# Histogram products in one block, or four at a time within the first stage's steps, in a graph network on one core

**Profile.** The page is one execution under the profiler, slowest core; times in us unless marked ns, Lnnn a source line. Parts: engine busy times, 40 slices in busy tenths (PEclk is TensorE's granted clock), DMA queues, the critical chain, the costliest instruction groups (busy, mean ns, idle before and its releaser), DMA issues. The chain is left out here.

```text
span 2817.8 us, 66935 instructions
## 1 busy us (share of the span) xinstructions
PE 2307.7 (82%) x15087; PEld 1765.8 (63%) x15087; DVE 2434.6 (86%) x10654; ACT 1564.6 (56%) x5159; POOL 1691.7 (60%) x1641
## 2 busy tenths in 40 slices
PE   0677776887777888875899999999999969999997
PEld 0555555665555555553777777777777757777775
DVE  7588887999999899998899999999999967877876
ACT  0122222444443444442788888888888845555555
POOL 4777303555555555555466666666666657777775
PEclk9877787989998999997999999999999989999999
DMA  0266664545555555556466666666666545555553
GB/s 28 96 233 229 238 238 159 189 169 176 189 170 184 182 168 176 171 171 123 139 209 205 209 209 207 217 201 216 202 219 208 191 139 147 147 145 145 146 141 81
DMA packets 336731, 494.00 MB, mean 175 GB/s; under 512 B 52893, under 2 KB 248470, under 8 KB 336654
## 3 DMA queue, kind: packets, MB, share of 16 engines
q1 hardware_dynamic: 282062, 391.88, 42.4%
q0 software_dynamic: 54592, 101.31, 13.6%
HBM read 262.65 MB, written 235.32 MB: 177 GB/s over the span
## 5 line engine op out<-in xcount | busy, mean ns | idle before, releaser
L1080 ACT ACTIVATE junk<-bank,neg_off 128x256 bf16<-128x256 f32 (+1 forms) x416 | 219.1, 527 | 341.4 <-PE bank L704 337.3
L615 POOL DMA_INDIRECT ya<-in_edge_attr,trec x216 | 206.1, 954 | 319.0 <-DMA ya_d<-ya 268.4
L615 POOL DMA_INDIRECT xs<-in_x,trec x216 | 272.2, 1260 | 190.5 <-DMA trec<-trec_d 125.0
L701 PE MATMUL bank<-ident,dx 128*128 128x128 f32 x1568 | 257.8, 303 | 115.1 <-DMA dx<-in_x 66.0
L1477 DVE TENSOR_SCALAR ohlo<-iota,lohi,kst 128x128 f16<-128x128 f16 x1248 | 327.9, 331 | 3.8
L1033 ACT ACTIVATE dT<-bank 128x512 f32<-128x512 f32 x196 | 117.1, 597 | 362.6 <-PE bank L701 362.5
L1136 ACT ACTIVATE dx<-ds,nm,rs 128x128 f32<-128x128 f32 x784 | 312.1, 483 | 6.2 <-DVE nm L1624 2.1
L618 POOL DMA_INDIRECT x_d<-ax,last_idx x196 | 234.8, 1198 | 92.0 <-issue 71.1
L615 POOL DMA_INDIRECT xd<-in_x,x_idx x196 | 186.2, 950 | 171.5 <-DVE as L1690 120.7
L701 PEld LDWEIGHTS bank<-ident,dx 128*128 128x128 f32 x1568 | 192.8, 154 | 153.6 <-issue 88.2
L704 PE MATMUL bank<-ohhi,ohlo 128*128 128x196 f16 x1244 | 182.0, 258 | 119.8 <-DVE ohhi L1479 118.6
(11 more groups left out here) (352 smaller groups left out, 6649.6 us busy)
## 6 DMA issues: line engine op xcount, KB each, us to landing
dx<-in_x SPq DMA_DIRECT2D x98, 512.0 KB
x_d<-dx SPq DMA_DIRECT2D x98, 512.0 KB, 2.8
x_nodes<-dx SPq DMA_DIRECT2D x98, 512.0 KB, 3.8
dx<-x_nodes SPq DMA_DIRECT2D x98, 512.0 KB
out<-dx SPq DMA_DIRECT2D x98, 512.0 KB
ya_d<-ya SPq DMA_DIRECT2D x54, 520.0 KB, 4.7
wt<-in_L_gnn_W_rel SPq DMA_DIRECT2D x216, 64.0 KB
prev_r<-prev_d SPq DMA_DIRECT2D x98, 128.0 KB
```

The source lines that it names most:

```text
L615: pool.indirect_dma_start(dst, None, table, bass.IndirectOffsetOnAxis(at, 0)).then_inc(s, 16)
L701: return pe.transpose(ps, rows_, ident[0:n, 0:n])
L1080: act.activation(junk[:, t % 2, 0:width], rank_ps[t % 2][:, 0:width], ACT.Relu, bias=neg_off[:, 0:1], accum_out=rank[b.slot][:, t:t + 1]). ...
```

**Old kernel.**

| what | value |
|---|---|
| time, median of 3 runs | 2822.36 us (2818.17 to 2825.91) |
| the profiled execution: its time, its span | 2819.54 us, 2817.8 us |
| mean granted TensorE clock | 0.939 of full speed |
| TensorE matmul busy | 2307.7 us (82%) |
| VectorE busy | 2434.6 us (86%) |
| ScalarE busy | 1564.6 us (56%) |
| GpSimd busy | 1691.7 us (60%) |
| DMA, mean over the span | 175 GB/s |

**Computes.**

```python
# layer 0: relational graph convolution, mean per relation, 16 relations
seg = dst * 16 + edge_type
agg = segment_sum(x[src], seg) / max(segment_sum(1, seg), 1)
x = layernorm(x + relu(einsum('nri,rio->no', agg, W_rel) + x @ W_root + bias))
# layer 1: messages over the edges, summed by dst, then an update of each node
h = relu(concat([x[src], x[dst], edge_attr]) @ msg_W1 + msg_b1)
aggregated = segment_sum(h @ msg_W2 + msg_b2, dst)
u = relu(concat([x, aggregated]) @ upd_W1 + upd_b1) @ upd_W2 + upd_b2
x = layernorm(x + layer_norm(x + u, gamma, beta))
```

**Modification.** The 392 products no longer stand ahead of the loop. A new function `count_digits` makes those of two columns (four products); each of the 49 steps calls it twice, once after each of its two groups of four transposes. The steps of the first stage are written out on TensorE, where they were a loop of two steps a turn; the other engines keep their loops. GpSimd waits for `h_ps` before its first gather of the second stage.

```diff
@@ gpsimd
             for c in range(EC):
                 put(trec_d, t_i[:, 2, c:c + 1], rec[:, c, :], ROWS - 1, t_put)
 
+            pool.wait_ge(h_ps, 1)
             pool.wait_ge(t_back, 16)
@@ tensor
+            def count_digits(b, some):
+                pe.wait_ge(h_oh, 1)
+                for c in range(4 * b.n + some, 4 * b.n + some + 2):
+                    (more if c else first)(HIST1[0:16, 0:16], parts[0][:, c, :], parts[1][:, c, :])
+                    mm = (more if c else first)(HIST2[0:TOP, 0:16], parts[2][:, c, :], parts[3][:, c, :])
+                if c == EC - 1:
+                    mm.then_inc(h_ps, 1)
+
             def phase0(b):
                 d_transpose(b.back(-1), 0)
+                count_digits(b, 0)
                 d_transpose(b.back(-1), 1)
+                count_digits(b, 2)
                 d_root(b.back(-1), 0)
                 d_root(b.back(-1), 1)
 
             for h in range(2):
                 d_transpose(At(0, 0), h)
             for h in range(2):
                 d_root(At(0, 0), h)
-
-            pe.wait_ge(h_oh, 1)
-            for c in range(EC):
-                (more if c else first)(HIST1[0:16, 0:16], parts[0][:, c, :], parts[1][:, c, :])
-                mm = (more if c else first)(HIST2[0:TOP, 0:16], parts[2][:, c, :], parts[3][:, c, :])
-            mm.then_inc(h_ps, 1)
-            each(pe, N0, 2, 1, phase0)
+            for n in range(N0):
+                phase0(At(0, n))
             pe.wait_ge(h_oh, 2)
             first(HIST1[:, 0:LOW], ones[0:16, :], flat_h[0][0:16, :])
```

**Forecast.** The prediction took TensorE's 10.06 us block to delay the first stage, and TensorE to pace steps at clock 0.50. 2822.4 - 10.1 + 4 gave about 2816 us, range 2808 to 2825 us.

**Effect.** New time over old: 1.0051, so slower.

The change makes the kernel slower: 2835.49 us in the median of 9 runs (2831.38 to 2841.99) against 2822.97 us for the kernel before (9 runs, 2818.17 to 2826.38). The ratio is 1.0051, with a 95% interval from 1.0037 to 1.0064. The forecast was 2816 us.

What follows compares the result with a forecast made beforehand.

Steps and rivals of the forecast that it cites:

- 10.1 us gained: Start of the first stage: without the block of 392 products the whole stage starts about 10.1 us earlier.
- 4 us lost: First stage's steps: the second four products cost 0.3 us on some 13 to 15 steps, about 4 us.
- the first four products of a step: TensorE's steps in the first stage: these fall into a 0.77 us wait for ScalarE's copy.
- The step of the forecast that failed: Second four products, ahead of the root products: 0.3 us with two operand type changes, on 13 to 15 steps.
- The number of steps: First stage: some 13 to 15 steps pay for the second four; VectorE had waited for TensorE 13 times, 7.2 us.
- A smaller term: TensorE's first stage: the written out steps drop its loop, which was counted as nothing.
- The strongest way to the other side: All 49 first-stage steps 0.5 us longer: 24.5 us against 10.1 gained, about 2837 us; slower by over 0.3%: chance 0.08.

**Why the forecast was wrong.**

The forecast was 2816 us, from 10.1 us gained and 4 us lost; the kernel became 12.5 us slower.

The gain was read rightly. The block of 392 products had held up TensorE for 10.06 us, and ScalarE and VectorE behind it, and without it the first reciprocal on VectorE came 11.2 us earlier. Nor is the gain lost behind the stage as a matter of course: with all eight products of a step behind its first four transposes the kernel took 2818.51 us against 2826.94 us before, a ratio of 0.9969 (0.9955 to 0.9984). That the first four products of a step cost nothing was right, too: at the lower clock it is 1.88 us from the first transposes to the second ones in both kernels, since the four stand in TensorE's wait for ScalarE's copy.

**The main cause** of the 12.5 us is the place of the second four products. They stand between the second four transposes and the root products (those with `w_root`, which VectorE waits for), where TensorE has no wait to fill. Moving all eight products from in front of the second transposes to behind them, with the same instructions, turned 2818.51 us into 2840.57 us: 22 us for the place alone. The change has half of them there and lost as much within the noise: its ratio to the kernel before is 1.0051, and 1.0053 with all eight there.

The step of the forecast that failed is the price of these four: "0.3 us for the second four with the two changes of operand type, on some 13 to 15 steps: about 4 us". Both factors were too small.

- The price of one: at the lower clock, 0.50 of full speed, a step of TensorE went from 7.71 to 8.19 us, so 0.48 us. The small products are 16 columns wide, and 8 of them need only 0.2 us by the block's rate; but the four were preceded by 0.33 us of issue, and the weights of the root products, which had been loaded while the transposes still ran, now came behind them: 1.23 us behind the start of the second transposes' weights instead of 0.70 us.
- The number of steps: it was counted from the waits of the kernel before, as if it were fixed. It was not. In the two traces 47 steps took 316.97 us before and 339.13 us after, and steps of over 7.6 us went from 1 to 16. The 12 to 13 waits of before at 0.48 us would explain 6 us of these 22; the rest came from more steps at the lower clock. The granted clock from 116 to 436 us fell from 0.78 to 0.70, and to 0.72 with all eight products behind; it was 0.80 with all eight in front. At full clock the steps stayed at 6.5 us in all kernels, and VectorE waited for no root product in them.

How the two hang together: when TensorE has to wait for the next unit's load, its clock may fall: after the change it was 1.00 from 155 to 160 us and 0.50 from 163 to 200 us, with a wait of 2.52 us for a load in between. The kernel before then had a few steps of 7.0 to 7.8 us and was mostly back at 6.5 us after one or two. After the change TensorE fell behind by more in each such step and stayed there: from 165 to 200 us it was busy 32.69 of 35 us at a clock of 0.50 throughout. The Trainium skill's "TensorE: Matmul & The Clock Gate" (Part 1, the HAM clock gate, and its section on oscillation) says that the lower clock is the default, that activity lifts it and that waits for DMA bring it back. The fall at the wait of 2.52 us agrees with that; the 35 us of 93% busy TensorE at 0.50 do not, if busy is what the profile calls busy. What made the clock come back sooner before, and so late after, was not isolated: a wide product added to each step went with a clock of 0.75, but its ratio to the kernel before, 1.0033 (1.0017 to 1.0048), overlaps that of the change. So that the clock stays low because the steps are longer is an argument, and not shown; that the place of the products costs the time is shown.

A smaller term was set to nothing: the written out steps. With them alone, and the block kept, the kernel took 2832.05 us against 2826.94 us (1.0018, from 1.0008 to 1.0029), so about 5 us (GpSimd's added wait was in that run as well). In that trace the queue that fetches instructions moved 9 more packets (31 instead of 22, 0.15 MB), and three loads of a unit came over 6 us behind their issue, where the longest before was 5.9 us. The Trainium skill's "Runtime: NRT & Kernel Launch" (Instruction fetch mechanics) says that instructions come in blocks of 16 KiB through a DMA queue, which is mostly hidden; the trace agrees with the size (0.15 MB in 9 packets). Whether the fetches cost the 5 us is not shown: the fastest arrangement, 8.4 us faster than before, has the same packets and eight loads of over 6 us, and in the trace with the steps alone written out the 47 steps took 3.0 us more than before, and the stretch behind the first one-hots of the second stage 4.7 us more. The cause of this term stays open.

Two more losses in the trace stand behind the steps. TensorE was behind and at the lower clock at the stage's end, so VectorE waited 6.38 us instead of 1.46 us for the products that spread the histograms, and from the last reciprocal of the stage's steps to the first one-hots of the second stage it took 21.7 us instead of 16.1 us. This does not follow the place of the products: it was 19.6 us with all eight in front and 15.9 us with all eight behind. From the first one-hots to the end it took 5.2 us more than before, and 4.7 to 9.7 us more in the traces of the four variants that were run beside it; no cause was found for this. Each of these is a single trace, so chance may have a part in it. The forecast had counted nothing behind the stage.

The strongest way to the other side had been put as all 49 steps 0.5 us longer, for 24.5 us and a time of about 2837 us. That time is near the 2835.49 us measured, but by luck: the 0.5 us is right at the lower clock only (0.48 us), at full clock the products cost nothing, and the rest came from more steps at the lower clock.

**What to carry to other kernels.**

Small products that are moved into a loop should stand where the engine waits anyway: the same eight products fitted into the wait for another engine's copy, and cost 22 us over 49 steps one place further on. An engine with two clocks has to be judged at its lower one, and the share of time at that clock is not a constant of the kernel; a step that becomes the bottleneck there can stay there. The gap ahead of the small products, whose operand type is another than that of the transposes, was longer than the products' own weight loads (0.33 us of issue against 0.16 us for four of them at the lower clock); that the type causes the gap was not tried by itself.

**What the runs showed of the hardware.**

TensorE stayed at the lower of its two clocks (granted 0.50, 1.2 GHz) for 35 us while the profile showed it 93% busy, with no wait above 0.6 us on PE; its clock did not return just because it had no long waits. At that clock four products of 16 columns between two groups of fp32 products lengthened a step by 0.48 us, and in a wait by nothing. Writing out 49 steps of TensorE in place of a loop, with one wait added on GpSimd, cost about 5 us (0.18%, interval 0.08% to 0.29%), where nothing had been expected.
